# Expert rows in regions with running counts, 38 blocks of 256 rows, the first 15 beside the drain

## The chip, the cores and the metric

The kernel runs on one core of one Trainium2 chip. Five engines work side by side from queues of their own: PE (TensorE, matmuls), DVE (VectorE), ACT (ScalarE), POOL (GpSimd) and SP (SyncE, which here only issues DMAs). The metric is the device time of one launch in microseconds (us).

## The reference

128 images are cut into 8x8 patches of 28x28x3; the first linear layer, a state-space mixer and a mixture of six experts follow. Cut to what matters (b=128 images, 65 tokens, d=128, E=6, h=512):

```python
tokens = einsum('bpi,hi->bph', patches, W) + b          # K = 2352
h = concat([cls, tokens], 1) * pos_embed
# mixer on layernorm(h): in_proj, depthwise conv + silu, dt/B/C projections,
x = exp(delta * A) * x + delta * B * u                   # a scan over the 65 tokens, 8 states
y = sum_n(x * C) + u * D;  h = h + concat([v, y]) @ out_proj_w.T
# experts on x = layernorm(h):
probs = softmax(x @ w_gating); e = argmax(probs); gate = top1 / (top1 + top2 + 1e-9)
xn = layernorm(x) * gamma
h = h + gate * (gelu(xn @ w1[e]) @ w2[e])                # each token goes to one expert
```

Everything is float32. There are 128 * 65 = 8320 token rows, and C is as large as the number of rows, so that none is dropped.

## The kernel before, in words

**The token stage** has 16 chunks of 8 images. `PERIODS` counts 19 periods: in period c, PE multiplies chunk c by the patch weights (19 k-tiles, L333 and L341), works on the mixer of chunk c-1 (`front`, `variance`, `project`) and on the output projection and row layout of chunk c-3 (`out_proj`, `rows`). DVE does `evacuate(c-1)`, `outputs(c-3)`, `normalise` and `conv(c-1)`, `residual(c-3)`, `inputs(c-2)`, `scan(c-2)`, `softplus(c-1)`, `stats(c-3)`, in this order. Periods 16 to 18 hold no new chunk: they are the drain. `evacuate` (L700) is the first instruction of DVE in a period, so its starts mark the periods.

SP loads the next chunk's patches (six pieces of 768 KB and a small one), writes the small B and C tensor of a chunk to DRAM (`store_bc`) and reads it back broadcast over the partitions (`spread_bc`, two of 1040 KB). Its queue is in program order: what stands behind a wait waits too.

**Routing** finds for every token its expert, its gate and a row number in a scratch tensor in DRAM. It is done in two batches of row tiles (128 rows each, 65 tiles): `BATCH` is tiles 0 to 31, then 32 to 64. `route_mask`, `route_gate` and `route_slots` are some 45 short DVE instructions; those of batch 0 stand in period 11 (`ROUTE_AT`). Each batch has its own range of the scratch, in which the rows of an expert are rounded up to 128: 37 blocks and 38 blocks. POOL then scatters the tiles, one indirect DMA each (L960). Because the ranges have gaps, ACT fills the whole scratch with a "no token" mark in periods 1 to 11 (L516), one piece of 512 KB a period.

**The expert stage** starts when the drain and the routing of batch 1's inputs are through: the DVE program has `class_rows` and then the steps. It handles 75 blocks of 128 rows. All of w1 and w2 lie in SBUF (two DMAs of 1536 KB). For a block, SP loads its rows (L318), DVE normalises them (`norm_rows`, L923) and copies the block's w1 to a fixed place (`weights`, L930), PE transposes (L468), multiplies by w1 (L476), ACT applies gelu (L642), PE multiplies with w2 (L486) so that rows come out on partitions, DVE adds gate times result to the row (`gated`, L935) and POOL stores the rows to their tokens by an indirect DMA (L975). Steps are software-pipelined: in a step PE does the transpose of block s, the up product of s-1, the down product of s-2. `NU` = 10 row buffers. The routing of batch 1 stands in DVE's steps 3 to 6, and from block 5 on POOL issues two scatters of batch 1 and one store in turn; SP loads the rows of block 37 and later only when all 33 tiles of batch 1 have been scattered.

## Time and profile before

| | |
|---|---|
| time, median of 3 runs | 649.45 us (647.46 to 650.02) |
| the profiled execution: time, span | 645.37 us, 643.6 us |
| mean granted clock of PE | 0.934 |
| busy: PE, DVE, ACT, POOL | 84%, 66%, 39%, 23% |
| bytes moved | 136.97 MB, mean 213 GB/s |

### The profile page before, as it was taken

To read this page: it belongs to the slowest core of one execution; us is meant where nothing else is said; L and a number is where in the kernel's file an instruction comes from. 1 tells how busy PE (TensorE), PEld (TensorE's weight loads), DVE (VectorE), ACT (ScalarE), POOL (GpSimd) and SP (SyncE) were. 2 spreads that over 40 slices of the span, in tenths; PEclk is the share of its full clock that TensorE was granted. 3 is DMA by queue.
4 is the path that set the end of the run, shared out by engine and by line. 5 is a ranking of instruction groups with operands and counts; after the bars stand their busy time and mean duration, and the time that the engine had idled before them with its cause. 6 is when DMAs were issued, how large, how long until landed. Compare 5 with 4: busy or idle time off the path is not lost.

```text
span 643.6 us, 8625 instructions
## 1 busy us (share of the span) xinstructions
PE 542.7 (84%) x2466; PEld 320.0 (50%) x2466; DVE 422.6 (66%) x835; ACT 253.9 (39%) x526; POOL 150.9 (23%) x144
## 2 busy tenths in 40 slices
PE   6899989999999998993999997324789655999992
PEld 2343334443443443441444443113779555999992
DVE  1124877987887888788789789984754322555550
ACT  0144444444444443442444445501534222455550
POOL 0000000000000000002878000000137777745452
PEclk9999989999999999996999999555879999999997
DMA  9959999999999999998699997830012222322210
GB/s 342 392 199 287 330 327 281 336 332 265 340 336 277 327 343 274 290 351 231 208 277 324 336 271 162 285 78 0 18 43 72 70 67 74 96 67 72 69 54 12
DMA packets 36732, 136.97 MB, mean 213 GB/s; under 512 B 6630, under 2 KB 17690, under 8 KB 34384
## 3 DMA queue, kind: packets, MB, share of 16 engines
q1 hardware_dynamic: 29552, 120.53, 61.0%
q0 software_dynamic: 4480, 8.87, 4.3%
q10 hardware_dynamic: 2656, 7.03, 3.0%
q8 instruction: 22, 0.36, 0.2%
q14 instruction: 22, 0.18, 0.1%
HBM read 121.72 MB, written 15.34 MB: 213 GB/s over the span
## 4 chain that ended last, share of the span: by engine, by line
PE 44%; DMA 28%; DVE 9%; POOL 7%; issue 4%; DVEq 3%; SPq 1%; ACT 1%; ACTq 1%; POOLq 0%
PE ps L333 18%; DMA ring<-x_main 18%; PE ps L476 8%; PE ps L486 7%; DMA bc_scratch<-bcs 7%; POOL expert_scratch L960 4%; DVEq L654 3%; DMA par<-late 2%; POOL tokens_out L975 2%; PE ps L398 1%; PE ps L410 1%; SPq L289 1%; PE ps L397 1%; PE ps L377 1%; PE ps L418 1%
## 5 line engine op out<-in xcount | busy, mean ns | idle before, releaser
L333 PE MATMUL ps<-ring,wt 128*128 128x512 f32 x576 | 274.3, 612 | 14.5 <-DMA ring<-x_main 8.6
L333 PEld LDWEIGHTS ps<-ring,wt 128*128 128x128 f32 x576 | 104.2, 192 | 142.8 <-issue 118.9
L960 POOL DMA_INDIRECT expert_scratch<-hrow,slot x65 | 77.2, 1188 | 320.0 <-DVE slot L890 300.5
L975 POOL DMA_INDIRECT tokens_out<-ring x75 | 73.5, 980 | 163.3 <-DVE ring L935 148.8
L486 PE MATMUL ps<-ring,hid 128*128 x600 | 82.8, 283 | 0.0
L476 PE MATMUL ps<-xe,w1e 128*128 128x128 f32 x600 | 82.8, 283 | 0.0
L476 PEld LDWEIGHTS ps<-xe,w1e 128*128 128x128 f32 x600 | 76.2, 199 | 0.0
L486 PEld LDWEIGHTS ps<-ring,hid 128*128 128x128 f32 x600 | 75.3, 197 | 0.8 <-issue 0.4
L760 DVE TENSOR_TENSOR_SCAN dB<-dA,dB 128x2080 f32<-128x2080 f32 x16 | 71.9, 4492 | 1.5
L576 ACT ACTIVATE dA<-delta,acol 128x256 f32<-128x256 f32 x128 | 52.8, 494 | 31.5 <-DVE delta L772 31.5
L642 ACT ACTIVATE hid<-ps 128x512 f32<-128x512 f32 x75 | 44.9, 598 | 41.3 <-PE ps L476 41.3
L930 DVE COPY w1e<-ring 128x512 f32 x75 | 34.8, 464 | 35.2 <-PE ps L476 27.8
L636 ACT ACTIVATE xe<-ps,par 128x128 f32<-128x128 f32 x75 | 27.6, 368 | 63.9 <-PE ps L468 63.9
L923 DVE TENSOR_SCALAR xnr<-ring 128x128 f32<-128x128 f32 x75 | 26.7, 356 | 33.2 <-DMA ring<-expert_scratch 32.7
L468 PE MATMUL ps<-cst,xnr 128*128 128x128 f32 x75 | 22.2, 296 | 29.9 <-DVE xnr L923 29.9
L709 DVE TENSOR_TENSOR dB<-du,bcr 128x2080 f32<-128x2080 f32 x16 | 37.2, 2327 | 10.4 <-DMA bcr<-bc_scratch 9.7
L410 PE MATMUL ps<-vu,par 64*128 64x256 f32 x128 | 21.0, 452 | 27.1 <-DVE vu L722 27.1
L718 DVE TENSOR_TENSOR hC<-hC 128x1040 f32<-128x1040 f32 (+2 forms) x48 | 38.0, 791 | 3.9
L935 DVE SCALAR_TENSOR_TENSOR ring<-ps,ring 128x128 f32<-128x128 f32 x75 | 26.2, 349 | 21.3 <-PE ps L486 21.3
L729 DVE TENSOR_TENSOR vh<-ps,rs 128x256 f32<-128x256 f32 x32 | 12.1, 419 | 39.8 <-ACT rs L542 39.8
L714 DVE TENSOR_TENSOR hC<-dB,bcr 128x2080 f32<-128x2080 f32 x16 | 37.2, 2325 | 1.5
L410 PEld LDWEIGHTS ps<-vu,par 64*128 64x128 f32 x128 | 12.5, 211 | 39.1 <-DVE vu L722 28.1
(147 smaller groups left out, 469.4 us busy)
## 6 DMA issues: line engine op xcount, KB each, us to landing
ring<-x_main SPq DMA_DIRECT2D x96, 768.0 KB, 12.9
bcr<-bc_scratch SPq DMA_DIRECT2D x32, 1040.0 KB, 11.2
ring<-expert_scratch SPq DMA_DIRECT2D x75, 69.0 KB, 2.0
expert_scratch<-w1e ACTq DMA_DIRECT2D x10, 512.0 KB, 5.2
ring<-w SPq DMA_DIRECT2D x2, 1536.0 KB, 13.4
ring_rem<-x_rem SPq DMA_DIRECT2D x16, 96.0 KB, 15.7
tokens_out<-ring POOLq DMA_INDIRECT x75, 2.3
wt<-w_main ACTq DMA_DIRECT2D x6, 192.0 KB, 9.3
```

The costliest lines, as they stand in the source:

```text
L333: m = pe.matmul(psT[c % 2][:, :], wt[:, t, :], ring[:, t // SK, (t % SK) * CW:(t % SK + 1) * CW], start=(t == 0), stop=False)
L410: m = pe.matmul(by_image(dst[:, 0:HW], LP), wo[r, 2 * half + i, :], src, start=(i == 0), stop=(i == 1))
L476: m = pe.matmul(ps[2 + a % 2][:, c * 128:c * 128 + 128], w1e[:, a % 2, c * 128:c * 128 + 128], xe[:, a % 2, :], start=True, stop=True)
L486: m = pe.matmul(ps[4 + a % 2][:, 0:D], hid[:, a % 2, c * 128:c * 128 + 128], w2_sb[:, ds(e + c * D, D)], start=(c == 0), stop=(c == 3))
L576: i = nc.scalar.activation(by_image(by_state(dA[:, :])[:, n, :], L)[:, :, 1:L], by_image(delta[:, :], L)[:, :, 1:L], ACT.Exp, scale=acol[: ...
L642: nc.scalar.activation(hid[:, a % 2, :], ps[2 + a % 2][:, :], ACT.Gelu).then_inc(s_hid, 1)
L709: nc.vector.tensor_tensor(by_state(dB[:, :]), du[:, :].rearrange("p (o f) -> p o f", o=1).broadcast_to([128, NS, FW]), by_state(bcr[:, k % ...
L714: nc.vector.tensor_tensor(hC[:, :], dB[:, :], bcr[:, k % 2, NS * FW:2 * NS * FW], ALU.mult).then_inc(s_hc, 1)
L718: nc.vector.tensor_tensor(hC[:, 0:w * FW], hC[:, 0:w * FW], hC[:, w * FW:2 * w * FW], ALU.add)
L760: nc.vector.tensor_tensor_scan(dB[:, :], dA[:, :], dB[:, :], 0.0, ALU.mult, ALU.add).then_inc(s_scan, 1)
L960: nc.gpsimd.indirect_dma_start(out=xsd, out_offset=bass.IndirectOffsetOnAxis(ap=slot[:, t:t + 1], axis=0), in_=hrow[:, t, :], in_offset=No ...
L975: nc.gpsimd.indirect_dma_start(out=out.rearrange("b l d -> (b l) d"), out_offset=bass.IndirectOffsetOnAxis(ap=x[:, O_TK:O_TK + 1].bitcast( ...
```

## The change

- **Layout of the scratch.** Each expert has a region of its own of `RB` = 34 blocks of 256 rows. Counts run on from batch 0 to batch 1 (`cnt`, `first`), so that a block is partly filled by either batch, and only the last block of an expert is padded. A step does 256 rows (`XR`); there are 38 blocks. A block's place and expert come from two small tables (`block_of`, `expert_of`), which SP reads into registers. Blocks that don't exist point to a dummy block.
- **No fill.** ACT's 11 fills are gone. SP writes one dummy block early and, after the routing of batch 1, six tails of "no token" rows (L363).
- **Batches.** `BATCH` is tiles 0 to 39, then 40 to 64; `ROUTE_AT` moves from 11 to 13. POOL issues the 40 scatters in one run.
- **15 blocks beside the drain.** Blocks 0 to 14 (`NXA`) are full blocks of batch 0. The loop of periods ends at 16, and the drain is written out by hand on PE, ACT and DVE with expert steps between its parts; the routing of batch 1 stands after DVE's step 10. SP loads the rows of block 15 and later only when batch 1's 25 tiles have been scattered. POOL issues them six at a time ahead of the stores of blocks 6, 7, 8 and 9, and one ahead of that of block 10.
- **Experts.** w1 and w2 of a block (256 KB each) are loaded by SP for each block into three buffers each (`NW`); DVE's copy of w1 is gone. w2 is now the stationary operand, so the result comes out with channels on partitions; ACT copies it to SBUF (`yt`) and PE transposes it back. The up product fills two PSUM banks in one buffer (`ps_up`), so that the next up product waits for the gelu. Results go to six buffers (`NY`).

The core of the diff:

```diff
-BATCH = [(0, 32), (32, NT)]
-NXB = [((t1 - t0) * 128 + E * 127) // 128 for t0, t1 in BATCH]
-BASE = [0, NXB[0]]
-NXT = sum(NXB)
+BATCH = [(0, 40), (40, NT)]
+XR = 256
+RB = (B * L + XR - 1) // XR + 1
+DUMMY = E * RB
+NXA = (BATCH[0][1] * 128 - E * (XR - 1) + XR - 1) // XR
+NXT = (B * L + E * (XR - 1)) // XR
+NXB = [NXA, NXT - NXA]
+BASE = [0, NXA]
 NX = max(NXB)
-NU = 10
+NU, NW, NY = 10, 3, 6
...
+        ROUTE_AT = BATCH[0][1] // TT + 3
...
+            blocks = xsd.rearrange("(n t p) d -> n p t d", t=2, p=128)
+            def load_rows(a):
+                if a >= NU:
+                    sp.wait_ge(s_add[a % NU], 32 * (a // NU))
+                i = sp.value_load(block_of[0:1, a:a + 1], min_val=0, max_val=DUMMY)
+                sp.dma_start(xs_sb[:, a % NU, :, :], blocks[ds(i, 1)].rearrange("o p t d -> (o p) t d")).then_inc(s_xs[a % NU], 16)
+            def load_weights(a):
+                e = sp.value_load(expert_of[0:1, a:a + 1], min_val=0, max_val=E - 1)
+                if a >= NW:
+                    sp.wait_ge(s_up, a - NW + 1)
+                sp.dma_start(w1e[:, a % NW, :], w1[:, ds(e, 1), :].rearrange("p o h -> p (o h)")).then_inc(s_w1e[a % NW], 16)
+                if a >= NW:
+                    sp.wait_ge(s_dn, a - NW + 1)
+                sp.dma_start(w2e[:, a % NW, :].rearrange("p (c d) -> p c d", d=D),
+                             w2[:, ds(e * (H // 128), H // 128), :]).then_inc(s_w2e[a % NW], 16)
...
+                    sp.wait_ge(s_route, 1)
+                    sp.wait_ge(s_scat[0], 16 * BATCH[0][1])
+                    for a in range(NW):
+                        load_rows(a)
+                        load_weights(a)
+            for a in range(NW, NXA + 2):
+                if a < NXA:
+                    load_rows(a)
+                if a - 2 >= NW:
+                    load_weights(a - 2)
+            sp.wait_ge(s_route, 2)
+            for e in range(E):
+                row = sp.value_load(tail_of[0:1, e:e + 1], min_val=0, max_val=E * RB * XR - XR)
+                sp.dma_start(xsd[ds(row, XR), :].rearrange("(t p) d -> p t d", t=2), pad[:, :, :]).then_inc(s_pad, 16)
+            sp.wait_ge(s_scat[1], 16 * (BATCH[1][1] - BATCH[1][0]))
+            sp.wait_ge(s_pad, 16 * (E + 1))
+            load_rows(NXA)
+            load_rows(NXA + 1)
+            for a in range(NXA, NXT):
+                if a + 2 < NXT:
+                    load_rows(a + 2)
+                load_weights(a)
...
+            def expert_step(a):
+                if a < NXT:
+                    pe.wait_ge(s_xn, a + 1)
+                    if a >= 2:
+                        pe.wait_ge(s_xp_out, a - 1)
+                    for t in range(2):
+                        m = pe.transpose(psXi[a % 2][:, t * 128:t * 128 + 128], xnr[:, a % 2, t, :], ident)
+                    m.then_inc(s_xp, 1)
+                if 1 <= a <= NXT:
+                    b = a - 1
+                    pe.wait_ge(s_w1e[b % NW], 16 * (b // NW + 1))
+                    pe.wait_ge(s_xp_out, b + 1)
+                    if b >= 1:
+                        pe.wait_ge(s_hid, b)
+                    for c in range(4):
+                        m = pe.matmul(ps_up[:, c * XR:c * XR + XR], w1e[:, b % NW, c * 128:c * 128 + 128],
+                                      xe[:, b % 2, :], start=True, stop=True)
+                    m.then_inc(s_up, 1)
+                if 2 <= a <= NXT + 1:
+                    b = a - 2
+                    pe.wait_ge(s_w2e[b % NW], 16 * (b // NW + 1))
+                    pe.wait_ge(s_hid, b + 1)
+                    if b >= 1:
+                        pe.wait_ge(s_dn_out, b)
+                    else:
+                        pe.wait_ge(s_zo, G)
+                    for c in range(4):
+                        m = pe.matmul(psDn[:, 0:XR], w2e[:, b % NW, c * 128:c * 128 + 128], hid[:, b % 2, c, :],
+                                      start=(c == 0), stop=(c == 3))
+                    m.then_inc(s_dn, 1)
+                if 3 <= a <= NXT + 2:
+                    b = a - 3
+                    pe.wait_ge(s_dn_out, b + 1)
+                    if b >= 1:
+                        pe.wait_ge(s_ys, b)
+                    else:
+                        pe.wait_ge(s_bc_out, G)
+                    for t in range(2):
+                        m = pe.transpose(psYo[:, t * 128:t * 128 + 128], yt[:, b % 2, t * 128:t * 128 + 128], ident)
+                    m.then_inc(s_yp, 1)
...
+            front(G - 1)
+            variance(G - 1)
+            out_proj(G - 3)
+            project(G - 1)
+            expert_step(0)
+            rows(G - 3)
+            for a in range(1, 4):
+                expert_step(a)
+            out_proj(G - 2)
+            expert_step(4)
+            rows(G - 2)
+            expert_step(5)
+            expert_step(6)
+            out_proj(G - 1)
+            expert_step(7)
+            rows(G - 1)
             class_out()
+            expert_step(8)
+            class_row()
+            expert_step(9)
+            pe.wait_ge(s_hrow, 2 * G + 1)
+            ranks(1, G)
+            for a in range(10, NXT + 3):
+                expert_step(a)
...
+                    act.wait_ge(s_xp, a + 1)
+                    if a >= 2:
+                        act.wait_ge(s_up, a - 1)
+                    nc.scalar.activation(xe[:, a % 2, :], psXi[a % 2][:, 0:XR], ACT.Copy, scale=gcol).then_inc(s_xp_out, 1)
+                if 1 <= a <= NXT:
+                    b = a - 1
+                    act.wait_ge(s_up, b + 1)
+                    if b >= 2:
+                        act.wait_ge(s_dn, b - 1)
+                    nc.scalar.activation(hid[:, b % 2, :, :], ps_up[:, :].rearrange("p (c f) -> p c f", c=4),
+                                         ACT.Gelu).then_inc(s_hid, 1)
+                if 2 <= a <= NXT + 1:
+                    b = a - 2
+                    act.wait_ge(s_dn, b + 1)
+                    if b >= 2:
+                        act.wait_ge(s_yp, b - 1)
+                    nc.scalar.activation(yt[:, b % 2, :], psDn[:, 0:XR], ACT.Copy).then_inc(s_dn_out, 1)
...
+            evacuate(G - 1)
+            outputs(G - 3)
+            normalise(G - 1)
+            conv(G - 1)
+            norm_rows(0)
+            residual(G - 3)
+            expert_step(0)
+            inputs(G - 2)
+            softplus(G - 1)
+            expert_step(1)
+            scan(G - 2)
+            outputs(G - 2)
+            expert_step(2)
+            stats(G - 3)
+            expert_step(3)
+            inputs(G - 1)
+            residual(G - 2)
+            expert_step(4)
+            scan(G - 1)
+            expert_step(5)
+            stats(G - 2)
+            outputs(G - 1)
+            expert_step(6)
+            residual(G - 1)
+            expert_step(7)
+            stats(G - 1)
+            class_residual()
+            expert_step(8)
+            class_stats()
+            expert_step(9)
+            route_mask(1)
+            expert_step(10)
+            route_gate(1)
+            route_slots(1)
+            for a in range(11, NXT + 4):
+                expert_step(a)
...
+            pool.wait_ge(s_route, 1)
+            for t in range(*BATCH[0]):
+                scatter(0, t)
+            late_rows = list(range(*BATCH[1]))
             for a in range(NXT):
+                if a == 6:
+                    pool.wait_ge(s_route, 2)
+                if a >= 6:
+                    for t in late_rows[(a - 6) * 6:(a - 5) * 6]:
+                        scatter(1, t)
...
                 store(a)
```

The order of the instructions shows three places. The first is PE at the end of the token stage: the last piece of patches (`ring_rem`), the mixer of chunk 15, and what follows. Before:

```order
L341 MATMUL ps<-ring_rem,wt_rem 128x512
L372 MATMUL ps<-hb,cen 128x512
L377 MATMUL ps<-hb,win_c 64x256 x4
L385 MATMUL ps<-sq,one_d 64x256 x2
L410 MATMUL ps<-vu,par 128x256 x4
L397 MATMUL ps<-vu,lhs_bc 32x260
L398 MATMUL ps<-vu,lhs_z 128x260
L418 MATMUL ps<-iw,h2T 128x134 x4
L410 MATMUL ps<-vu,par 128x256 x4
```

Now, the same place (L501 transposes a block's rows, L510 and L522 are the products with w1 and w2):

```order
L450 MATMUL ps<-vu,lhs_bc 32x260
L451 MATMUL ps<-vu,lhs_z 128x260
L501 MATMUL ps<-cst,ring 128x128 x2
L471 MATMUL ps<-iw,h2T 128x134 x4
L501 MATMUL ps<-cst,ring 128x128 x2
L510 MATMUL ps_up<-ring 128x256 x4
L501 MATMUL ps<-cst,ring 128x128 x2
L510 MATMUL ps_up<-ring 128x256 x4
L522 MATMUL ps<-ring 128x256 x4
```

Expert work moved in right behind the last `project`, and the transposes of block 0 stand ahead of `rows` (L471).

The second place is DVE where the chunks end, from `conv` of chunk 15 on (L848). Now:

```order
L848 SCALAR_TENSOR_TENSOR cv<-vh,par,cv 128x260 x4
L1049 TENSOR_SCALAR ring<-ring 128x128 x2
L858 TENSOR_TENSOR h2T<-ps,hb 128x256 x2
L1049 TENSOR_SCALAR ring<-ring 128x128 x2
L813 TENSOR_TENSOR dB<-du,bcr 128x2080
L870 TENSOR_SCALAR spb<-eb 128x260
```

Before, `residual` (L754, now L858) followed `conv` at once; `norm_rows(0)` (L1049), which needs the first block of rows from the scratch, now stands ahead of it.

The third is POOL from the first scatter to the last. Before, two scatters and a store in turn, sixteen times:

```order
L960 DMA expert_scratch<-hrow,slot 9600x138 x32
L975 DMA tokens_out<-ring 8320x128 x6
L960 DMA expert_scratch<-hrow,slot 9600x138 x2
L975 DMA tokens_out<-ring 8320x128
L960 DMA expert_scratch<-hrow,slot 9600x138 x2
```

Now:

```order
L1135 DMA expert_scratch<-hrow,slot 52480x138 x40
L1143 DMA tokens_out<-ys,ring 8320x128 x12
L1135 DMA expert_scratch<-hrow,slot 52480x138 x6
L1143 DMA tokens_out<-ys,ring 8320x128 x2
L1135 DMA expert_scratch<-hrow,slot 52480x138 x6
L1143 DMA tokens_out<-ys,ring 8320x128 x2
L1135 DMA expert_scratch<-hrow,slot 52480x138 x6
L1143 DMA tokens_out<-ys,ring 8320x128 x2
L1135 DMA expert_scratch<-hrow,slot 52480x138 x6
L1143 DMA tokens_out<-ys,ring 8320x128 x2
L1135 DMA expert_scratch<-hrow,slot 52480x138
```

All 25 scatters of batch 1 now stand within the stores of blocks 6 to 9, eight stores of 128 rows.

## Rows read from the trace of the kernel before

**Rows 1.** windows: us; busy of PE, PEld, DVE, ACT, POOL; granted clock, DMA, GB/s

```profile
400.00:430.00 30.00, 10.31 (x36) 6.90 (x36) 25.98 (x36) 10.31 (x22) 0.00 (x0) 0.52 0.73 210
560.00:600.00 40.00, 40.00 (x361) 40.00 (x361) 22.92 (x63) 20.34 (x43) 20.41 (x21) 1.00 0.25 68
```

**Rows 2.** groups of instructions, shapes kept apart, whole span

```profile
L960 POOL DMA_INDIRECT expert_scratch<-hrow,slot x65 | 77.2, 1188 | 320.0 <-DVE slot L890 300.5 <-issue 18.9 <-DVE ring L935 0.6
...
L975 POOL DMA_INDIRECT tokens_out<-ring x75 | 73.5, 980 | 163.3 <-DVE ring L935 148.8 <-issue 14.5
L760 DVE TENSOR_TENSOR_SCAN dB<-dA,dB 128x2080 f32<-128x2080 f32 x16 | 71.9, 4492 | 1.5
...
L714 DVE TENSOR_TENSOR hC<-dB,bcr 128x2080 f32<-128x2080 f32 x16 | 37.2, 2325 | 1.5
...
L923 DVE TENSOR_SCALAR xnr<-ring 128x128 f32<-128x128 f32 x75 | 26.7, 356 | 33.2 <-DMA ring<-expert_scratch 32.7 <-issue 0.5
L935 DVE SCALAR_TENSOR_TENSOR ring<-ps,ring 128x128 f32<-128x128 f32 x75 | 26.2, 349 | 21.3 <-PE ps L486 21.3
L508 ACT ACT_TABLE_LOAD x18 | 23.1, 1283 | 5.7 <-issue 5.4
```

**Rows 3.** timeline of DVE: start us, us, instruction; the starts of six periods

```profile
72.61 0.75 DVE L700 SCALAR_TENSOR_TENSOR hb<-ps,par 128x512 f32<-128x512 f32 x1 [0.81 <-PE ps L341]
...
99.46 0.75 DVE L700 SCALAR_TENSOR_TENSOR hb<-ps,par 128x512 f32<-128x512 f32 x1 [1.34 <-PE ps L341]
...
265.72 0.75 DVE L700 SCALAR_TENSOR_TENSOR hb<-ps,par 128x512 f32<-128x512 f32 x1 [0.49 <-PE ps L341]
...
300.58 0.75 DVE L700 SCALAR_TENSOR_TENSOR hb<-ps,par 128x512 f32<-128x512 f32 x1
...
371.72 0.75 DVE L700 SCALAR_TENSOR_TENSOR hb<-ps,par 128x512 f32<-128x512 f32 x1 [0.44 <-PE ps L341]
...
394.63 0.75 DVE L700 SCALAR_TENSOR_TENSOR hb<-ps,par 128x512 f32<-128x512 f32 x1 [0.18 <-PE ps L341]
```

**Rows 4.** window of one period of the token stage with a fill

```profile
163.20:187.30 24.10, 23.17 (x73) 9.82 (x72) 19.64 (x32) 10.68 (x23) 0.00 (x0) 1.00 1.01 318
```

**Rows 5.** DMA issues: count, KB each, median us to landing

```profile
expert_scratch<-w1e ACTq DMA_DIRECT2D x10, 512.0 KB, 5.2
...
expert_scratch<-hrow,slot POOLq DMA_INDIRECT x65, 3.0
```

**Rows 6.** timeline of POOL, first, twelfth and last scatter of batch 0

```profile
300.93 1.10 POOL L960 DMA_INDIRECT expert_scratch<-hrow,slot  x1 [300.49 <-DVE slot L890]
...
317.56 4.21 POOL L960 DMA_INDIRECT expert_scratch<-hrow,slot  x1 [0.30 <-issue]
...
354.46 0.95 POOL L960 DMA_INDIRECT expert_scratch<-hrow,slot  x1 [0.30 <-issue]
```

**Rows 7.** timeline of DVE, the scan beside the twelfth scatter

```profile
316.51 4.49 DVE L760 TENSOR_TENSOR_SCAN dB<-dA,dB 128x2080 f32<-128x2080 f32 x1
```

**Rows 8.** chain that ended last, in order of time: start us, us, what

```profile
109.54 5.35 PE ps L333 x12
...
480.13 0.89 PE ps L486 x8
481.14 0.89 PE ps L476 x8
...
540.26 2.29 DMA tokens_out<-ring
542.57 2.11 DMA ring<-expert_scratch
```

**Rows 9.** timeline of ACT in the drain, the eight decays of chunk 15

```profile
413.69 3.30 ACT L576 ACTIVATE dA<-delta,acol 128x256 f32<-128x256 f32 x8 [3.68 <-DVE delta L772]
```

**Rows 10.** window of the first expert blocks after the drain

```profile
448.00:456.10 8.10, 6.26 (x27) 5.70 (x27) 5.06 (x16) 3.99 (x8) 0.00 (x0) 0.52 0.00 0
```

**Rows 11.** timeline of POOL, the last store

```profile
633.46 0.97 POOL L975 DMA_INDIRECT tokens_out<-ring  x1 [0.30 <-issue]
```

362 lines of the change are left out of this document (179 added, 183 removed).

## The prediction

> **What bounds the kernel now.** Windows over the span come first: from the last chunk on, the reader is to see PE busy 10.3 of 30 us at a granted clock of 0.52 in the drain, and 40 of 40 us at clock 1.00 later in the expert stage [rows 1]. So three stretches have three limits. In the token stage PE is nearly full and the DMA engines too [rows 4]; a period takes 22.9 us at best (its last two rows) [rows 3]. In the drain the chain of DVE (products 2.3 us, scan 4.5 us) rules, and PE waits for it. In the expert stage PE rules at 1.90 us for 128 rows, 0.89 for each product and 0.11 for the transpose [rows 8], with an exception: near 540 us, with the last scatters, the chain runs over POOL, a store's landing (2.29) and a load of rows (2.11) [rows 8]. The stage from the last chunk (394.6) to the last store (634.4) [rows 3, 11] is 240 us, of which the 75 blocks need 142 on PE. The change aims at the other 98.
>
> **Token stage.** Each fill moves 512 KB [rows 5]; at 318 GB/s with the DMA engines full [rows 4] that is 1.65 us, eleven times. Bound from below, nothing: PE hides them. Bound from above, all that the periods with fills are longer than 22.9: 3.9 in the one from 72.6 to 99.5, and 5.9 over the seven up to 265.7 [rows 3], 9.8 together. I take 7.0, because the DMA share is full in these periods, though the last four, without fills, also take 23.5 on average. The routing of batch 0 costs 34.9 - 22.9 = 12.0 us of its period [rows 3], and will again in period 13. With 40 tiles for 32 and about six more dependent short steps I take 14.8 (12.0 to 18). The last chunk's `evacuate` then starts at 394.6 - 7.0 + 2.8 = 390.4, and the scatters can start two periods of 23.5 earlier, at 343.4.
>
> **Batch 0's 40 scatters, a new wait.** Before, 32 scatters were through at 355, far from any need. One takes 0.96 and 0.30 to issue when POOL is alone, but 53.5 / 31 = 1.73 us beside the token stage [rows 6]: the twelfth took 4.21 us and ended just after DVE's scan of 4.49 us [rows 6, 7]. Up to 390.4 that gives 27 scatters, and 13 are left: 13 * 1.27 and 1.3 for one blocked by the product of `outputs`. The last starts at 407.0 and lands 3.0 later [rows 5]; reading the register (0.4, an estimate from DVE's 0.4 us pauses ahead of its own such reads) and the load (2.1) [rows 8] put `norm_rows(0)` at 412.6. DVE would be there at 400.0 (`evacuate`, `outputs`, `normalise` and `conv` are 9.6). Behind it in DVE's queue stand `residual` of chunk 13, all scans and both remaining `outputs`; PE and ACT wait with them. The wait costs the drain 12.6 us.
> The Trainium skill (SBUF — State Buffer, "SBUF: two separate sides") says that a DVE operation with two SBUF inputs and a GpSimd operation that reads SBUF shut each other out for the whole instruction; by that rule the scan is to blame, the trace agrees (4.21 beside 4.49), and were POOL not shut out, 40 * 1.27 would end at 394, without this wait.
>
> **The drain with eleven expert steps, walked.** DVE's own work from 412.6 to the end of batch 1's routing: two scans (4.6 with the drain), two `outputs` (5.5), two `inputs` (2.4), one softplus (2.6), three `residual` (0.8), three `stats` (1.3), twelve `norm_rows` and seven `gated` of two instructions of 0.35 each (13.3) [rows 2], class rows 0.9, routing 12.5 for 25 tiles; the parts of the mixer are those that make up the 19.6 us of a full period [rows 4]. That is 60.6. Its waits: 2.2 for the second block's rows, loaded behind 512 KB of weights. 7.5 at `residual` of chunk 14: its `out_proj` stands on PE behind steps 1 to 3, and step 2 waits until ACT has done the eight decays (3.3) [rows 9], which wait for the scan, and a table load (1.3) [rows 2]; PE starts again at 433 at half clock. 3.7 at `stats` of chunk 15 (PE steps 6 and 7 and `rows` ahead), 2.5 for the class row behind PE's step 8, 4.0 for ACT's table load and rstd behind its step 9. Together 19.9, so batch 1's routing ends at 412.6 + 80.5 = 493.1.
>
> **Batch 1's 25 scatters, the wait that decides.** They can't start before 493.1, and eight stores stand among them: the last starts 0.25 + 24 * 1.27 + 8 * 1.28 = 41.0 later [rows 2], at 534.1, lands at 537.1, and the rows of block 15 are in SBUF at 539.6. At 493.1 PE still has blocks 12, 13 and 14 to begin, some 14 us. It then stands still for about 30 us. Before, the same 33 scatters (L960) lay beside 33 blocks of work. What is late next, if this stall went: PE itself.
>
> **After it.** A block of 256 rows on PE: a record of 128 columns takes 0.111 and one of 512 takes 0.446 [rows 8], so 256 columns take 0.223 on the line between; 16 of these and 4 transposes of 0.111 make 4.01 us (3.9 to 4.15), against 3.79 before. The two transposes back are what is new. Left are 23 transposes, 24 up and 25 down products and 26 transposes back: 98.3 us. The restart is at half clock: 448 to 456 shows 0.52 for the first blocks [rows 10], which I price at 3 (0 to 6). Last gelu and copy 2, `gated` 0.9, two stores 2.3, and 9.2 from the last store's end to the end of the span [rows 11]. 540.5 + 98.3 + 2 + 3 + 0.9 + 2.3 + 9.2 = 656.2 us of span.
> The Trainium skill (TensorE: Matmul & The Clock Gate, Part 1, "Wait — 56ns, not 53.3ns?") gives a matmul N columns at 2.4 GHz plus 2.5 ns. By that, with two such passes a record, 256 columns take 0.218 and 50 products 1.8 us less in all; it meets the row at 128 columns (0.112 against 0.111) but not at 512 (0.432 against 0.446).
>
> **What is hidden.** The loads of weights (512 KB a block, 1.65 us at 318 GB/s) and rows and stores (the 25% DMA share at 1.90 us of [rows 1], so 0.95 for 256 rows) are 2.6 us of 4.01; ACT has a gelu of 1024 columns and two copies, about 2; POOL two stores, 2.56. DVE's copies of w1 go, but they cost nothing where PE was full. The single up buffer lets 2.2 us pass between two up products, and gelu needs 1.3.
>
> **Sum.** 656.2 of span and the 1.8 around it are 658.0, against 645.4 of the profiled execution; the median of the runs shown lies 4.1 above that, so 662 us.
>
> **Rivals.**
> 1. Faster: the drain runs without DVE's waits. If PE's steps never stand ahead of DVE's needs, routing ends at 412.6 + 60.6 = 473, all behind it moves by 20, and the time is 642. It decides when routing ends before 477. For it: every wait rests on my walk. Against: each has a named step in front of it in PE's or ACT's queue.
> 2. No change: batch 0's scatters are in time (start at 337 or fewer blocked): no wait at `norm_rows(0)`, 12 less, 650. Against it are 1.73 us apiece [rows 6].
> 3. Slower still: PE stays at 1.2 GHz in the drain as it did from 400 to 450 [rows 1]. Nine steps of 4 more are 36, of which some 20 fall into DVE's waits or segments: 678.
> 4. The expert steady state is bound by SP or the DMA engines, not by PE: two register reads and three issues a block (0.4 each) are 2, and the w2 load waits for a product just done. At 4.5 a block it is 11 more: 673.
>
> **How the numbers follow.** Forecast 0.48, rivals 0.16, 0.10, 0.14, 0.12. A measurement tells 0.5% (3.2 us) from no change. The forecast's own range is 650 to 674 from its bounds (fills, clock, routing, PE rate); up to 642 and down to the two slow cases the range is 641 to 682. Faster: rival 1 and a corner of the forecast, 0.17. Same: rival 2 and some of the forecast's lower end, 0.13. Slower 0.70.
>
> **What would show it.** Right: `evacuate` of chunk 15 near 390; DVE's `norm_rows(0)` idle some 12 us for the load from the scratch; batch 1's first scatter near 493; then PE idle some 30 us with DVE waiting for the load of block 15 near 540; from there 4.0 us a block to the end. Wrong: routing over before 477, PE without a gap near 510 to 540, blocks at 4.5 us or more, or a clock of 0.5 up to 490.

## The result and the profile after

| | before | after |
|---|---|---|
| time, median, both on the same chip | 648.46 us (644.77 to 650.02) | 655.63 us (654.57 to 659.48) |
| the profiled execution: time, span | 645.37 us, 643.6 us | 654.57 us, 652.3 us |
| start of the last chunk's `evacuate` | 394.63 us | 391.53 us |
| end of the last store | 634.43 us | 643.73 us |
| PE, one pass over 256 rows | 3.79 us | 3.89 us |

The ratio of the times is 1.013, 95% interval 1.0067 to 1.0192: the changed kernel is slower by 1.3%, where 662 us had been forecast, 12.6 us above the 649.45 us known then. Measured are 7.2 us more than before.

Windows of the changed kernel (us; busy of PE, PEld, DVE, ACT, POOL; granted clock, DMA share, GB/s), which answer to [rows 1]:

```profile
400.00:430.00 30.00, 9.02 (x28) 5.62 (x26) 13.86 (x19) 6.83 (x15) 7.45 (x8) 0.56 0.49 133
510.00:540.00 30.00, 1.04 (x4) 0.95 (x5) 1.64 (x6) 0.32 (x1) 20.14 (x21) 0.50 0.20 64
...
560.00:600.00 40.00, 40.00 (x208) 35.23 (x207) 11.20 (x40) 19.17 (x32) 20.40 (x21) 1.00 0.71 202
```

The first line is the drain: DVE, which was busy 26 of 30 us there, is now busy 13.9, since it waits. The second is a hole that the kernel before did not have: for 30 us hardly anything but POOL works (20.1 us; PE 1.0, DVE 1.6). The third is the steady state, PE full at 2.4 GHz.

The starts of DVE's `evacuate` (L804, the old L700) in the timeline answer to [rows 3]:

```profile
260.17 0.75 DVE L804 SCALAR_TENSOR_TENSOR hb<-ps,par 128x512 f32<-128x512 f32 x1 [0.49 <-PE ps L394]
...
306.54 0.75 DVE L804 SCALAR_TENSOR_TENSOR hb<-ps,par 128x512 f32<-128x512 f32 x1
344.39 0.75 DVE L804 SCALAR_TENSOR_TENSOR hb<-ps,par 128x512 f32<-128x512 f32 x1
...
391.53 0.75 DVE L804 SCALAR_TENSOR_TENSOR hb<-ps,par 128x512 f32<-128x512 f32 x1
```

265.72 [rows 3] has become 260.17, and the period with routing takes 37.85 us where it took 34.9.

The timelines around the two waits, SP, POOL and DVE; a bracket is the idle time ahead and what ended it. First batch 0, then batch 1:

```profile
408.63 0.96 POOL L1135 DMA_INDIRECT expert_scratch<-hrow,slot  x1 [0.30 <-issue]
412.00 0.42 SPq L317 DMA_DIRECT2D ring<-expert_scratch  x1
414.30 0.60 DVE L1049 TENSOR_SCALAR ring<-ring 128x128 f32<-128x128 f32 x2 [13.12 <-DMA ring<-expert_scratch]
...
492.09 0.96 POOL L1135 DMA_INDIRECT expert_scratch<-hrow,slot  x1 [15.44 <-DVE block_of L1037]
532.71 0.96 POOL L1135 DMA_INDIRECT expert_scratch<-hrow,slot  x1 [0.31 <-issue]
536.02 2.74 SPq L317 DMA_DIRECT2D ring<-expert_scratch  x3
538.30 0.60 DVE L1049 TENSOR_SCALAR ring<-ring 128x128 f32<-128x128 f32 x2 [36.76 <-DMA ring<-expert_scratch]
```

Each time POOL's last scatter, its landing, SP's load and DVE's norm follow each other with nothing beside them. The waits of DVE inside the drain:

```profile
445.14 0.76 DVE L858 TENSOR_TENSOR h2T<-ps,hb 128x256 f32<-128x256 f32 x2 [4.29 <-PE ps L463]
466.45 0.94 DVE L885 BATCH_NORM_STATS2 bst<-hrow 128x6 f32<-128x128 f32 x4 [3.13 <-ACT hrow L658]
472.58 0.30 DVE L900 BATCH_NORM_STATS2 bst<-hrow 128x6 f32<-128x128 f32 x1 [3.06 <-ACT hrow L743]
478.27 0.19 DVE L923 TENSOR_TENSOR gt<-gt 128x25 f32<-128x25 f32 x1 [4.14 <-ACT gt L667]
```

Four waits for PE's and ACT's queues, where the prediction has its list. The timeline of PE at the hole's end:

```profile
538.96 0.69 PE L501 MATMUL ps<-cst,ring 128*128 128x128 f32 x2 [34.17 <-DVE ring L1049]
539.44 3.62 PE L510 MATMUL ps_up<-ring 128*128 128x256 f32 x8
542.85 2.58 PE L522 MATMUL ps<-ring 128*128 128x256 f32 x8
545.27 0.38 PE L533 MATMUL ps<-cst,wt 128*128 128x128 f32 x2
545.49 0.38 PE L501 MATMUL ps<-cst,ring 128*128 128x128 f32 x2
545.70 1.89 PE L510 MATMUL ps_up<-ring 128*128 128x256 f32 x8
```

PE stands for 34.2 us, starts again at half clock (3.62 us for eight records of 256 columns; the granted clock from 539 to 542 is 0.50) and is at full clock from 545 on (1.89 for eight, granted clock 1.00). The chain that ended last says the same: where [rows 8] had a store's landing, it now has the last scatter's, then PE alone (start us, us, what):

```profile
532.71 2.27 DMA expert_scratch<-hrow,slot
536.02 2.25 DMA ring<-expert_scratch
539.65 3.41 PE ps_up L510 x8
543.06 2.37 PE ps L522 x8
545.87 1.73 PE ps_up L510 x8
547.60 1.73 PE ps L522 x8
549.76 1.73 PE ps_up L510 x8
```

**Where the time went.** The last chunk comes 3.1 us earlier than before. From there to the end of the last store the kernel before took 239.8 us (394.63 to 634.43) and the changed one takes 252.2 (391.53 to 643.73). PE's expert work is 38 x 3.89 = 147.8 us instead of 75 x 1.90 = 142.5, 5.3 more; what is not expert work on PE has gone from 97.3 to 104.4. So the blocks beside the drain brought nothing: their time came back as a longer drain and the hole behind it.

### The profile page after: what moved, and what is told of

It is laid out like the page before. It is cut to its first block, busy times and chain, and to the rows that moved or that the text cites. A ratio compares the mean times of both kernels' runs of the same rounds, so it can differ in the third digit from the quotient of the medians.

```text
span 652.3 us, 7067 instructions
## 1 busy us (share of the span) xinstructions
PE 539.6 (83%) x1951; PEld 301.8 (46%) x1951; DVE 385.6 (59%) x786; ACT 252.4 (39%) x490; POOL 157.4 (24%) x145
## 3 DMA queue, kind: packets, MB, share of 16 engines
q10 hardware_dynamic: 1072, 1.73, 0.8%
## 4 chain that ended last, share of the span: by engine, by line
PE 44%; DMA 22%; POOL 14%; issue 8%; DVE 5%; DVEq 2%; SPq 2%; ACT 2%; ACTq 1%; POOLq 0%
PE ps L386 18%; DMA ring<-x_main 14%; POOL expert_scratch L1135 11%; PE ps_up L510 8%; PE ps L522 8%; DMA bc_scratch<-bcs 4%; DVEq L755 2%; DMA par<-late 2%; POOL tokens_out L1143 2%; PE ps L451 1%; PE ps L463 1%; PE ps L394 1%; PE ps_up L430 1%; DVE dB L864 1%; PE ps L450 1%
## 5 line engine op out<-in xcount | busy, mean ns | idle before, releaser
L1143 POOL DMA_INDIRECT tokens_out<-ys,ring x76 | 80.3, 1056 | 107.2 <-DVE ys L1061 89.2
L510 PE MATMUL ps_up<-ring 128*128 128x256 f32 x304 | 78.3, 404 | 10.3 <-ACT ring L691 10.3
L522 PE MATMUL ps<-ring 128*128 128x256 f32 x304 | 72.9, 383 | 0.3 <-ACT wt L698 0.3
L1061 DVE SCALAR_TENSOR_TENSOR ys<-ps,ring 128x128 f32<-128x128 f32 x76 | 23.0, 345 | 78.7 <-PE ps L533 78.4
L510 PEld LDWEIGHTS ps_up<-ring 128*128 128x128 f32 x304 | 59.0, 205 | 17.9 <-issue 10.5
L522 PEld LDWEIGHTS ps<-ring 128*128 128x128 f32 x304 | 58.9, 194 | 9.0 <-issue 0.6
L691 ACT ACTIVATE ring<-ps_up 128x1024 f32<-128x1024 f32 x38 | 38.9, 1023 | 52.3 <-PE ps_up L510 52.3
L501 PE MATMUL ps<-cst,ring 128*128 128x128 f32 x76 | 15.9, 293 | 47.5 <-DVE ring L1049 47.5
L1049 DVE TENSOR_SCALAR ring<-ring 128x128 f32<-128x128 f32 x76 | 22.6, 344 | 54.5 <-DMA ring<-expert_scratch 54.5
L822 DVE TENSOR_TENSOR dB<-dB 128x1040 f32<-128x1040 f32 (+2 forms) x48 | 38.0, 791 | 3.9
L818 DVE TENSOR_TENSOR dB<-dB,bcr 128x2080 f32<-128x2080 f32 x16 | 37.2, 2325 | 1.5
L501 PEld LDWEIGHTS ps<-cst,ring 128*128 128x128 f32 x76 | 9.7, 149 | 50.2 <-DVE ring L1049 49.4
L848 DVE SCALAR_TENSOR_TENSOR cv<-vh,par,cv 128x260 f32<-128x260 f32 x64 | 28.5, 487 | 2.4
## 6 DMA issues: line engine op xcount, KB each, us to landing
ring<-x_main SPq DMA_DIRECT2D x96, 768.0 KB, 12.6
```

What stands on the lines that cost most here:

```text
L510: m = pe.matmul(ps_up[:, c * XR:c * XR + XR], w1e[:, b % NW, c * 128:c * 128 + 128], xe[:, b % 2, :], start=True, stop=True)
L522: m = pe.matmul(psDn[:, 0:XR], w2e[:, b % NW, c * 128:c * 128 + 128], hid[:, b % 2, c, :], start=(c == 0), stop=(c == 3))
L691: nc.scalar.activation(hid[:, b % 2, :, :], ps_up[:, :].rearrange("p (c f) -> p c f", c=4), ACT.Gelu).then_inc(s_hid, 1)
L818: nc.vector.tensor_tensor(dB[:, :], dB[:, :], bcr[:, k % 2, NS * FW:2 * NS * FW], ALU.mult).then_inc(s_hc, 1)
L822: nc.vector.tensor_tensor(dB[:, 0:w * FW], dB[:, 0:w * FW], dB[:, w * FW:2 * w * FW], ALU.add)
L848: i = nc.vector.scalar_tensor_tensor(out=dst, in0=src, scalar=w[:, tap:tap + 1], in1=dst, op0=ALU.mult, op1=ALU.add)
```

## The experiments

All are edits of the changed kernel, and "before" is the kernel before on the same chip as each. The time of the changed kernel itself is 655.63 us. The medians of the kernel before lie between 647.4 and 648.5 us in all sets of runs, so times of different sets can be compared to about 1 us.

| | edit | us | ratio to before, 95% |
|---|---|---|---|
| pool_first | no store among batch 1's scatters | 645.85 | 0.9983 (0.9957 to 1.001) |
| pool_half | two store instructions among them | 646.03 | 0.9979 (0.9954 to 1.0005) |
| norm_late | norm_rows(0) later, B and C earlier | 652.79 | 1.0077 (1.0044 to 1.0109) |
| norm_pool | norm_late and pool_first | 640.63 | 0.9903 (0.9871 to 0.9936) |
| sp_bc | B and C earlier | 665.57 | 1.0282 (1.0221 to 1.0343) |
| norm_only | norm_rows(0) later | 662.43 | 1.0222 (1.0188 to 1.0256) |
| fill_back | 11 transfers of 512 KB back | 662.95 | 1.024 (1.0181 to 1.0299) |
| back_twice | transposes back done twice | 662.40 | 1.0222 (1.0163 to 1.0281) |
| seq | blocks behind the drain | 648.65 | 1.0012 (0.9995 to 1.0028) |
| seq_sp | seq, SyncE's order mended | 637.37 | 0.9832 (0.9774 to 0.989) |
| seq_buf | seq_sp, more buffers, two steps in a hole | 617.09 | 0.9525 (0.9472 to 0.9578) |
| buf_late | seq_buf without steps in the hole | 620.38 | 0.9603 (0.9544 to 0.9661) |

The start of `evacuate(15)` in the profiled executions of the twelve kernels that share the token stage unchanged lies between 390.3 and 393.4, so differences of 3 us between single profiles are no effect; where less matters, distances within one trace are used.

### The stores among the scatters: pool_first, pool_half

```diff
                 if a == 6:
                     pool.wait_ge(s_route, 2)
-                if a >= 6:
-                    for t in late_rows[(a - 6) * 6:(a - 5) * 6]:
+                    for t in late_rows:
                         scatter(1, t)
                 store(a)
```

> POOL issues all 25 scatters of batch 1 in one run as soon as the routing is done, ahead of the store of block 6, instead of six before each store. Theory (the time that the change costs is the wait of block 15 for the last scatter): eight stores of 1.28 us no longer stand among the scatters, so the rows of block 15 come 10.2 us earlier (near 528 us instead of 538), PE's idle stretch falls from 34 to about 24 us, and the time falls by 8 to 10 us, to about 646; block 16 and 17 may wait 1 to 2 us for the stores of 6 and 7, which free their buffers. Rival (the costlier blocks of 256 rows and the transposes back set the end, and the idle stretch is made up elsewhere): within 2 us of 655.6.

Measured 645.85 us, 9.8 less. The first scatter of batch 1 starts at 493.52 and the last at 523.81, 30.3 us for 24 steps of 1.26, where the changed kernel needs 40.6 (492.09 to 532.71); PE's hole is 23.9 us.

`pool_half` has the slices `13` instead of `6` wide, so two store instructions are left among the scatters:

> The changed kernel with 13 scatters of batch 1 ahead of store 6 and 12 ahead of store 7, so that 2 instead of 8 store instructions stand among them (with none it measured 645.85 us). Theory (each instruction ahead of the last scatter costs POOL's cadence of 1.28 us, nothing else): 6 x 1.28 = 7.7 us less than 655.6, 648 us (646.5 to 649.5). Rival (a threshold: the gain came only from the stores' transfers no longer colliding with the scatters'): 652 us or more.

Measured 646.03 us. The gain doesn't need all stores moved, so there is no threshold of the sort that the rival claims. From first to last scatter it is 32.9 us (491.14 to 524.08), so 7.7 less than the changed kernel as worked out; from `evacuate(15)` to PE's restart the trace has 147.4 us in the changed kernel, 140.1 here (390.3 to 530.38) and 137.0 in pool_first (393.1 to 530.12). The two medians do not resolve the 2.6 us between the variants, and the time is 2.2 below the 648.2 that the traces' distances ask for. What is shown: each store ahead of the last scatter puts it off by 1.28 us (7.68 for six) to 1.29 (10.33 for eight), and each scatter takes 1.26.

### The wait for batch 0: norm_late, sp_bc, norm_only, norm_pool

`norm_late` has two edits: DVE does the softplus, the scan and the outputs before its first norm (PE and ACT take step 0 later to match, not shown below), and SP sends B and C of chunk 15 before it waits for the scatters of batch 0.

```diff
-            norm_rows(0)
             residual(G - 3)
-            expert_step(0)
             inputs(G - 2)
             softplus(G - 1)
-            expert_step(1)
             scan(G - 2)
             outputs(G - 2)
+            norm_rows(0)
+            expert_step(0)
+            expert_step(1)
             expert_step(2)
```
```diff
                 if c == G - 1:
+                    store_bc(G - 1)
+                    spread_bc(G - 1)
                     sp.wait_ge(s_ring_used, (SLOTS + 1) * G)
```

> The first block's norm_rows no longer stands in front of DVE's remaining mixer work: DVE does residual, inputs, softplus, scan and outputs of chunks 13 to 15 first, then norm_rows(0); PE and ACT take their step 0 behind rows(13) and the decays; SP sends B and C of chunk 15 ahead of its wait for batch 0's scatters. Theory (the 13 us that DVE stood at norm_rows(0) are a true loss, since scan, decay and PE's steps follow from it): batch 1's routing ends 10 to 14 us earlier than 491.8, all behind it shifts with it, time 642 to 646. Rival (DVE's wait was covered, since PE at half clock and the decays set the drain): routing ends within 3 us of 491.8 and the time stays at 653 to 657.

Measured 652.79 us: 2.8 less, not 10 to 14. That misses the theory. The rival (routing within 3 us, time 653 to 657) is missed too, if barely: routing ended 3.3 us earlier. Each edit was therefore also run alone.

> The changed kernel with one edit, which the version with norm_rows(0) behind outputs(14) had too: SyncE sends B and C of chunk 15 before it waits for batch 0's scatters. It tells whether that edit had a part in the 2.8 us gained there. Theory: none, since inputs(15) comes on DVE at about 437 us, 12 us behind the transfer of before: 655.6 us (654.5 to 657). Rival: it is worth the 2.8 us by itself, 652 to 653.5 us.

Measured 665.57 us: 10 more, from an edit that neither theory gave any cost. Its timeline of SP and POOL has B and C, the last scatter of batch 0 and the load that waits for it:

```profile
406.89 1.08 SPq L308 DMA_DIRECT2D bcr<-bc_scratch  x2
...
409.44 0.96 POOL L1137 DMA_INDIRECT expert_scratch<-hrow,slot  x1 [0.30 <-issue]
...
420.95 0.44 SPq L317 DMA_DIRECT2D ring<-expert_scratch  x1
```

The window of the same kernel between the last two:

```profile
407.00:419.00 12.00, 0.00 (x0) 0.00 (x0) 0.00 (x0) 0.15 (x1) 2.78 (x3) 0.50 0.87 201
```

The scatters are issued as early as in the changed kernel (0.8 us later), but the load that waits for them goes out at 420.95 instead of 412.00. In between the DMA engines are 87% busy, with the two transfers of 1040 KB of B and C. The last scatter is small, but it lands 10.4 us after its start, where in the changed kernel it took 2.3. From the chain that ended last, first here, then in the changed kernel:

```profile
409.44 10.42 DMA expert_scratch<-hrow,slot
```

```profile
408.63 2.30 DMA expert_scratch<-hrow,slot
```

In the changed kernel SP's wait for batch 0 happened to keep the large transfers back, and the engines were 12% busy from 407 to 412.

> The version with norm_rows(0) behind outputs(14), without its second edit: SyncE sends B and C of chunk 15 behind the first three blocks' rows and weights again, as in the changed kernel. With both edits it measured 652.79 us; the second edit by itself made the changed kernel 665.57 us, and the trace shows why: the two transfers of 1,040 KB that spread B and C take 10 us on the queues, the scatters of batch 0 land behind them, and SyncE's load of block 0 is issued at 420.95 instead of 412.00 us. Theory 1: without it the load is issued at 412 again and nothing waits for rows, but B and C of chunk 15, sent at 423.4, are there only at 423.4 + 9.6 = 433.0, and inputs(15) waits for them until then, where the version with both edits had it at 433.8: the same time, 652 us (650.5 to 653.5). Theory 2 (all that was missing in the 10 to 14 us expected was the spread's): the whole gain appears, 643 to 646 us.

Measured 662.43 us: both theories missed, the edit alone costs 6.8 us. Its timeline of DVE, POOL and SP in order of time:

```profile
408.76 4.49 DVE L862 TENSOR_TENSOR_SCAN dB<-dA,dB 128x2080 f32<-128x2080 f32 x1
...
409.30 4.71 POOL L1133 DMA_INDIRECT expert_scratch<-hrow,slot  x1 [0.30 <-issue]
...
413.35 2.33 DVE L816 TENSOR_TENSOR dB<-dB,bcr 128x2080 f32<-128x2080 f32 x1
...
414.32 2.18 POOL L1133 DMA_INDIRECT expert_scratch<-hrow,slot  x1 [0.30 <-issue]
...
418.92 0.42 SPq L317 DMA_DIRECT2D ring<-expert_scratch  x1
...
430.01 1.12 SPq L308 DMA_DIRECT2D bcr<-bc_scratch  x2
...
431.89 2.70 SPq L317 DMA_DIRECT2D ring<-expert_scratch  x3
...
443.05 0.60 DVE L1047 TENSOR_SCALAR ring<-ring 128x128 f32<-128x128 f32 x2 [14.72 <-DMA ring<-expert_scratch]
```

The work moved into DVE's wait delays what DVE waited for. Two of the last scatters take 4.71 and 2.18 us instead of 0.96, beside the scan (4.49) and a product (2.33), as in [rows 6, 7]; the load goes out 7 us later, B and C behind it too, and then the rows of block 3, issued behind the two transfers of 1040 KB, land only at 443. So an idle DVE in the changed kernel was not lost altogether: POOL scattered at full speed in it.

`norm_late` has both delays at once, and they overlap: its last two scatters are stretched in the same way (the last ends at 416.1) while the large transfers run, and its load goes out at 419.88. The changed kernel waits 13.1, 2.4 and 2.2 us at norms in the drain, 17.7 together; here 11.1 are left (3.7, 3.0, 2.4 and 2.1 between 418 and 431, each for a load that comes some 3 us behind the one ahead). New are 2.1 at the softplus, and 1.2 more at `residual` of chunk 15. 6.6 - 2.1 - 1.2 leave 3.3; PE's restart comes 3.3 us earlier (535.71), and 2.8 were measured.

`norm_pool`, with both changes:

> Both edits together. If the two waits lie one behind the other on the same path, their gains add: 18 to 24 us less than 655.6, so 632 to 638, which is also less than the kernel before. If one covers the other, the time is that of the better one alone, about 643 to 646.

Measured 640.63 us, above the 632 to 638 expected, since `norm_late` had been priced at 10 to 14 and gives 2.8. That the gains add holds: 2.8 and 9.8 are 12.6, and 15.0 was measured, which the spread of the medians allows. In the traces, `evacuate(15)` to PE's restart is 134.7 us (391.14 to 525.87) instead of 147.4, 12.7 less.

### The token stage and PE: fill_back, back_twice

```diff
             for c in range(G):
+                if 1 <= c <= 11:
+                    act.dma_start(spare[:, 1024 * (c - 1):1024 * c], cst_fill).then_inc(s_fill, 16)
```

> The changed kernel with eleven transfers of 512 KB put back in the periods 1 to 11, issued by ScalarE as in the kernel before, but to a buffer in DRAM that nobody reads. Theory: the fills had cost 5.5 us of the drain's start (evacuate of period 11 at 265.72 us before, 260.17 us after), and all behind it moves as a block: evacuate(15) at 397, time +5.5 us, 661 us (659 to 663). Rival (the stages behind have slack that takes it up, or the gain came from somewhere else): less than 1 us, 655 to 657 us.

Measured 662.95 us, 7.3 more; `evacuate` of the last chunk (L810 here) is at 399.26 instead of 391.53:

```profile
399.26 0.75 DVE L810 SCALAR_TENSOR_TENSOR hb<-ps,par 128x512 f32<-128x512 f32 x1
```

So the transfers cost their time in a stage where PE was 96% busy [rows 4] and seemed to hide them, and all of it reaches the end. The 7.0 of the prediction was nearer than the 5.5 read afterwards from one period start of either kernel.

```diff
-                    for t in range(2):
+                    for t in (0, 1, 0, 1):
                         m = pe.transpose(psYo[:, t * 128:t * 128 + 128], yt[:, b % 2, t * 128:t * 128 + 128], ident)
```

> The changed kernel with the two 128-column transposes of a block's result back done twice (the second pair writes the same values again). Theory: behind the wait for batch 1's rows the TensorE is the bound (it has no idle time from 545 to 635 us), so each of the 23 blocks there takes 0.22 us more (0.11 us for a record of 128 columns), and of the 15 blocks in the drain none shows: +5 us, 660.7 us (659 to 663). Rival (something else paces the blocks at 3.89 us, SyncE's queue or the transfers, with 0.61 of the DMA engines' time taken): no change, 655 to 657 us.

Measured 662.40 us, 6.8 more. Two steps of PE behind the hole:

```profile
547.50 0.60 PE L533 MATMUL ps<-cst,wt 128*128 128x128 f32 x4
547.94 0.38 PE L501 MATMUL ps<-cst,ring 128*128 128x128 f32 x2
...
551.61 0.60 PE L533 MATMUL ps<-cst,wt 128*128 128x128 f32 x4
552.05 0.38 PE L501 MATMUL ps<-cst,ring 128*128 128x128 f32 x2
```

A step takes 552.05 - 547.94 = 4.11 us, 0.22 more. From PE's restart to the end of the span it is 118.2 us (541.61 to 659.8) instead of 113.3: 4.9, as the theory has it. Ahead of the restart the span is 2.6 longer, 1.7 of it before `evacuate(15)` (393.2 instead of 391.5), within the spread of the profiles. So PE is the bound behind the hole: were SP or the DMA engines the bound, the added transposes would have been hidden.

### Another order: seq, seq_sp, seq_buf, buf_late

If blocks beside the drain only come back as a hole, the drain could be left short and the scatters of batch 1 put beside all of the blocks. In `seq` the drain runs with no expert work, routing of batch 1 comes at once behind it, then the 15 blocks, and POOL scatters before its first store. SP sends B and C of chunk 15 ahead of its wait, as in `norm_late`, and DVE does the drain in the order of the kernel before:

```diff
             evacuate(G - 1)
             outputs(G - 3)
             normalise(G - 1)
             conv(G - 1)
-            norm_rows(0)
             residual(G - 3)
-            expert_step(0)
             inputs(G - 2)
...
+            norm_rows(0)
+            expert_step(0)
             route_mask(1)
-            expert_step(10)
             route_gate(1)
             route_slots(1)
-            for a in range(11, NXT + 4):
+            for a in range(1, NXT + 4):
                 expert_step(a)
```

> The new blocks of 256 rows, regions, weights by DMA and no fill, but no expert work beside the drain: DVE, PE and ACT run the drain in the order of the kernel before, then norm_rows of blocks 0 and 1, the routing of batch 1 in one piece, then all steps; POOL issues the 25 scatters in one run as soon as it is done. Theory (what costs is that twelve expert steps put off the routing of batch 1, for whose scatters everything waits): routing ends near 460 us instead of 491.8, block 15's rows are there near 500 while PE reaches block 15 only near 520, so no idle stretch; from 460 us 38 blocks at 3.89 us, 3 for the clock, tail and end 16: span 626, time 628 (620 to 636). Rival (the expert steps beside the drain do save PE's time, 12 blocks of 3.9): 655.6 + 12 * 3.9 less the stretch of 34 that goes = about 668.

Measured 648.65 us, between the two. The drain came out as worked out: batch 1's first scatter starts at 458.49, where in the changed kernel it starts at 492.09, so the blocks in the drain, with the wait for batch 0, had put it off by 33.6 us. But SP's queue has two gaps:

```profile
479.98 0.33 SPq L326 DMA_DIRECT2D ring<-w  x1
494.73 0.40 SPq L317 DMA_DIRECT2D ring<-expert_scratch  x1
...
521.62 6.20 SPq L365 DMA_DIRECT2D expert_scratch<-pad  x6
530.67 2.74 SPq L317 DMA_DIRECT2D ring<-expert_scratch  x3
```

At 480 SP waits for store(0) to free a row buffer, which POOL issues behind 25 scatters, and the next block's weights stand behind that wait. At 521.6 it writes the six tails, ready since 458, behind the last weights, and block 15's load waits for them. `seq_sp` mends the order:

```diff
+            for a in range(NW, NXA):
+                load_weights(a)
+                if a + 2 >= 10 and a + 2 < NXA:
+                    load_rows(a + 2)
+                if a == 4:
+                    sp.wait_ge(s_route, 2)
+                if 4 <= a < 4 + E:
+                    # one tail
```

> The version of the changed kernel in which all expert steps but the first stand behind the drain measured 648.65 us, and its trace has two holes in the TensorE's row: 482 to 496 us, and 524.3 to 533.7 us. Theory 1: both are SyncE's order. Its queue reads rows(10), which waits for store(0), which POOL issues only behind the 25 scatters (490.2 us), and the weights of block 8 stand behind it; and the six tails are issued at 521.6 us behind the weights of block 14, so that the load of block 15 waits for them until 530.7 us though the last scatter was issued at 488.9 us. Edit: SyncE loads rows 0 to 9 at once, takes weights(a) ahead of rows(a + 2), and issues one tail behind each of the weights 4 to 9. Then both holes go: 14 - 2 (a wait of some us for the buffers of ys stays) + 9.4 = about 21 us, time 627 us (622 to 632). Theory 2 (the scatters beside the steps slow the transfers of weights and rows, the order has no part): the holes stay, 644 to 650 us.

Measured 637.37 us: 11.3 of the 21 expected. The second gap is gone (at 525.04 PE waits 0.5 us), of the first a part is left, as the timeline of SP and PE shows:

```profile
496.08 0.39 SPq L317 DMA_DIRECT2D ring<-expert_scratch  x1
...
499.04 0.69 PE L505 MATMUL ps<-cst,ring 128*128 128x128 f32 x2 [5.87 <-DVE ring L1035]
502.04 3.78 PE L514 MATMUL ps_up<-ring 128*128 128x256 f32 x8 [2.31 <-DMA ring<-w]
```

Rows of block 10 need the buffer that store(0) frees, at 496; the weights stand behind them again; and PE comes back at half clock. I had left only 2 us for what remains of the first gap. `seq_buf` takes the order away as a cause by buffers: 17 for rows and 16 for results, in space that the mixer has left by then:

```diff
-NU, NW, NY = 10, 3, 6
+NR, NU, NW, NY = 10, 17, 3, 16
+        def xs_of(a):
+            i = a % NU
+            flat = flat_ring[:, 2 * i * RW:2 * (i + 1) * RW] if i < NR else bcr[:, 0, 2 * (i - NR) * RW:2 * (i - NR + 1) * RW]
+        def ys_of(a):
+            i = a % NY
+            flat = (dB if i < 8 else dA)[:, 2 * D * (i % 8):2 * D * (i % 8 + 1)]
```

> The same order of SyncE, and buffers for 17 blocks of rows (7 of them in the B and C buffer that is free after outputs(14)) and 16 of results (in the two scan buffers that are free after outputs(15)), so that nothing waits for the stores while POOL scatters; the expert steps 0 and 1 stand in the TensorE's hole beside scan(15) and outputs(15), and the steps from 2 on behind the ranks of batch 1. Worked out: routing ends at 460, the last scatter is issued at 491.5, lands at 494.5, rows of block 15 are normed at 497; the TensorE's step 2 begins at 451, step 15 at 451 + 13 x 3.89 + 3 = 504.6, so it never waits; behind step 15 the changed kernel needs 652.3 - 539 = 113.3 us, less 3 for the half clock: span 615, time 617 us (611 to 624). If the steps in the holes of the drain put the routing off by their own time on DVE and PE (a rival: what is put into the drain comes out behind it), nothing is gained over the version without them: 625 to 630 us.

Measured 617.09 us, as worked out, 4.7% under the kernel before. PE's step 15 begins at 506.57 with 1 us of wait (504.6 and none expected), and PE has no other hole from step 2 on, as the windows show:

```profile
452.00:458.00 6.00, 6.00 (x19) 4.96 (x18) 5.41 (x27) 1.58 (x3) 0.00 (x0) 0.53 0.02 4
458.00:500.00 42.00, 42.00 (x217) 36.99 (x216) 14.54 (x57) 19.78 (x33) 28.97 (x31) 1.00 0.72 199
500.00:510.00 10.00, 9.02 (x46) 7.73 (x45) 2.28 (x8) 4.58 (x7) 7.65 (x8) 1.00 0.69 207
```

`buf_late` leaves the two steps out of the drain (the calls of steps 0 and 1 on PE, ACT and DVE stand behind the ranks):

> The version with 17 and 16 buffers (617.09 us), but with the expert steps 0 and 1 behind the ranks of batch 1 instead of in the TensorE's hole beside scan(15) and outputs(15). It tells what of its gain is owed to the hole. Theory: the drain gets shorter by what DVE no longer does in it (three norms of 0.6 us: ranks at 449.6 instead of 451.4), the TensorE starts step 0 at 450 and reaches step 15 at 450 + 15 x 3.89 + 3 = 511.5 instead of 506.6, so 5 us are lost: 622 us (620 to 624). Rival (the end is set by the scatters of batch 1, which end earlier here by 1.8 us): 615 to 617 us.

Measured 620.38 us, so the steps in the hole are worth 3.3 us of the 5 expected, or 2.3 by the traces (`evacuate(15)` to PE's step 15 is 115.4 us here and 113.1 in `seq_buf`); nearly all of the gain is the order and the buffers. In both, PE's 34 us hole is gone because 15 blocks (58 us) now lie beside the 25 scatters (31.6 us), their landing and one load.

## Why the prediction was right, and where its sizes were off

The chain was read rightly: two waits on POOL's scatters, a longer drain, and a hole that gives the blocks beside the drain back. None of its four rivals happened. The size was not as good: 12.6 us of slowing were forecast and 7.2 measured. Term by term:

- **Fills, 7.0.** fill_back shows 7.3, and the upper bound of 9.8 was not reached. Routing was priced at 14.8 over a plain period; 37.85 - 22.9 = 14.95. `evacuate(15)` 390.4, measured 391.5.
- **Batch 0.** Last scatter 407.0 against 408.63, norm 412.6 against 414.30, wait 12.6 against 13.1. The prediction applied to one scatter the Trainium skill's rule (SBUF — State Buffer, "SBUF: two separate sides") that a DVE operation with two SBUF inputs and a GpSimd operation that reads SBUF shut each other out for the whole instruction. norm_only agrees with it a second time, 4.71 us beside a scan of 4.49. What I left out is that the wait is thereby partly useful: filled with DVE work it moved out by 7 us. The "12 less" of the second rival is therefore no price of what filling the wait can win; what scatters in time would have won, no run shows.
- **The drain.** Batch 1's routing ends at 491.7 (493.1 expected). The waits one by one: the second norm 2.4 for 2.2, `residual(14)` 4.3 instead of 7.5, a third norm 2.2 and `residual(15)` 1.2 that were not listed, `stats(15)` 3.1 for 3.7, class row 3.1 for 2.5, ACT's rstd 4.1 for 4.0. With 0.3 more in `class_residual` these and the norms are 20.7 for 19.9, but the end of the routing was met more closely than its parts, by luck: DVE began 1.7 later and waited 0.8 longer, and its own work took 56.7 us (491.7 - 414.3 - 20.7), not 60.6. PE's step 2 did wait 10.3 for ACT behind decays and table load.
- **Batch 1.** 40.6 us from first to last scatter, 41.0 expected; pool_first and pool_half show that the stores in it cost 1.28 to 1.29 each. The block's rows were there at 538.3 (539.6). PE had less left at 492 than I thought (it stopped at 504.8, not near 507), so the hole is 34 and not 30 us; it costs nothing more, since its end is set by POOL.
- **After it, the mis-sized term.** The interpolated 0.223 us for a 256-column record is 0.216 (1.73 / 8), a block 3.89 us instead of 4.01: 98.3 becomes 95.4, 2.9 less. The estimate from the Trainium skill (TensorE: Matmul & The Clock Gate, Part 1), N columns at 2.4 GHz plus 2.5 ns for each of two passes, was 0.218, nearer than my line between 128 and 512 columns. Restart at half clock: 6.53 for the first step instead of 3.89, so 2.6 of the 3 priced. The last blocks cost 1.7 more than priced: results of the last three come within 3.7 us, and POOL stores them one behind the other until 643.73, 4.4 us behind DVE's last result, where I had 2.3. The end is 8.6 for 9.2.
- **From span to median.** The span is 652.3 for 656.2 (1.5 less at PE's restart, 1.7 from there to the last store, 0.6 at the end, rounding 0.1). To the time outside it I gave 1.8 (2.3), and to the median 4.1 more, because the shown runs of before lay so over its profiled one; here it is 1.1. These 3 us are the largest single error of the 6.4, and not one of the kernel: the profiled execution of before lay low among its runs, which says nothing of where that of after will lie.

What stays open: what the wait for batch 0 costs as such, since no run has its scatters in time with the blocks in the drain; why pool_half is not 2.6 us slower than pool_first in the medians, and what makes `evacuate(15)` vary by 3 us between profiles of kernels with the same token stage.

## To carry to other kernels

Work put beside a drain gains only if it does not put off what the next stage waits for: find the chain that lets that stage begin (here routing, scatters, landing, load) and see that it starts no later. Before filling a wait, ask what the waiting engine and queue leave alone meanwhile; here an idle DVE let POOL run, and a blocked SP kept 2 MB off the DMA engines. In a queue in program order put each load as far ahead as its buffers reach, and never short-lived needs (weights) behind a wait for a distant one (a store).

## What the runs showed of the hardware that was not expected

- Small indirect DMAs land behind large ones: with two broadcast transfers of 1040 KB on the way, the last scatter of batch 0 lands 10.4 us after its start and SP's load behind it goes out after 11.5 (sp_bc); without them, 2.3 and 3.4 us.
- SP's queue itself has a price: a load of rows and two of weights, with their two register reads, take it 3.2 and 2.8 us (the loads of rows start at 418.92, 422.15 and 424.94 in norm_only), where a block takes PE 3.89.
- Eleven DMAs of 512 KB cost 7.3 us, 0.67 each, in a stage where PE is 96% busy and the DMA engines are full [rows 4], less than half of the 1.65 us that each takes at 318 GB/s.
- A float32 product of PE in two records takes 0.216 us a record for 256 columns, 0.11 for 128, at a granted clock of 1.00, with no gap between the groups for 42 us on end (seq_buf, 458 to 500).
